# The hand-over between an attention phase and an expert phase: GpSimd's drain, the last scatters, slot bookkeeping and the first routed turn

### Which function is being tuned?

```python
x = x + xattn(ctx, layernorm(x), b, seq_len)       # 16 heads, masked keys, softmax
xn = layernorm(x)
shared = (silu(xn @ sw1) * (xn @ sw2)) @ sw3       # 256 -> 512 -> 256, every token
probs = softmax(xn @ rw + rb)                      # 8 experts
w, idx = top_k(probs, 2); w = w / sum(w)
routed = sum over the two chosen experts e of w_e * (silu(xn @ ew1[e]) * (xn @ ew2[e])) @ ew3[e]
x = x + shared + routed
```

### What does the change do?

GpSimd's drain at the end of both blocks is left out. The scatter of row 27 moves from the first phase into the second, which now scatters five rows (27 to 31). Row 28's stage is loaded in the first phase, and rows 29 and 30 get two stages of their own, so that their loads don't wait for a stage to come free. In the last step of the first phase, parts 1 to 5 of the bookkeeping of rows 28 and 29 come after that step's other work on VectorE. In the second phase the turn of the first routed tile comes after the last shared tile's gate, up and down products on TensorE (`late=True`), and so do the copies that belong to it on ScalarE and VectorE.

```diff
--- before.py
+++ after.py
@@ -267,13 +267,17 @@
         wait_for(act, self.gate_part, 3 * m)
         self.nc.scalar.activation(self.ex[:], self.diff[:], ACT.Exp).then_inc(self.exp_ready, 1)
 
-    def load_stage(self, sp, p, rows):
+    def load_stage(self, sp, p, rows, stage=None, stage_ld=None):
+        if stage is None:
+            stage, stage_ld = self.stages[:, p], self.stage_ld[p]
         for c in range(2):
-            sp.dma_start(self.stages[:, p, c], rows).then_inc(self.stage_ld[p], 16)
-
-    def scatter(self, pool, i, p, xn_rows):
+            sp.dma_start(stage[:, c], rows).then_inc(stage_ld, 16)
+
+    def scatter(self, pool, i, p, xn_rows, stage=None, stage_ld=None, loaded=None):
 
         g, J = self.nc.gpsimd, self.sh.J
+        if stage is None:
+            stage, stage_ld, loaded = self.stages[:, p], self.stage_ld[p], 32 * (i + 1)
         hold(pool, self.passed, self.scattered[p], 16 * 2 * J * i)
         hold(pool, self.passed, self.step, self.STEPS * (i + 1))
         g.tensor_copy(self.idx[p][:], self.slot_idx[:, :, bass.ds(J * (2 * i + p), J)]).then_inc(self.idx_ready, 1)
@@ -285,14 +289,14 @@
             hold(pool, self.passed, self.gate_part, 3 * i + 2)
             g.tensor_tensor(self.gates[:, 1], self.ex[:], self.gates[:, 0], ALU.mult).then_inc(self.gate_part, 1)
             hold(pool, self.passed, self.gate_part, 3 * i + 3)
-        hold(pool, self.passed, self.stage_ld[p], 32 * (i + 1))
-        g.tensor_copy(self.stages[:, p, :, :, self.sh.D], self.gates[:, :, J * p:J * p + J]).then_inc(self.gate_in, 1)
+        hold(pool, self.passed, stage_ld, loaded)
+        g.tensor_copy(stage[:, :, :, self.sh.D], self.gates[:, :, J * p:J * p + J]).then_inc(self.gate_in, 1)
         hold(pool, self.passed, self.idx_ready, 2 * i + p + 1)
         hold(pool, self.passed, self.gate_in, 2 * i + p + 1)
         for c in range(2):
             for j in range(J):
                 g.indirect_dma_start(xn_rows, bass.IndirectOffsetOnAxis(ap=self.idx[p][:, c, j:j + 1], axis=0),
-                                     self.stages[:, p, c, j, :], None).then_inc(self.scattered[p], 16)
+                                     stage[:, c, j, :], None).then_inc(self.scattered[p], 16)
 
 
 def attention_phase(nc, sh, rt, x, ctx, itok, att_b, rw, rb, out, xn_dram, slots_dram, ident, first_rows, first_w, first_split):
@@ -437,7 +441,7 @@
             for b in range(B - 4, B + 1):
                 single(b)
 
-        block = st.enter_context(nc.Block())
+        block = st.enter_context(nc.Block(no_gpsimd_drain=True))
 
         @block.sync
         def _(sp):
@@ -460,7 +464,7 @@
                 if cur and not old:
                     sp.dma_start(slots_dram[bass.ds(sh.SPARE0 + b * sh.TILE, sh.TILE), :].rearrange("(p r) d -> p (r d)", p=P),
                                  zero_rows).then_inc(spare_zeros, 16)
-                if old and (nxt or cur):
+                if old:
                     hold(sp, passed_sp, rt.scattered[p], staged)
                     sp.wait_ge(xn_st, stored)
                     rt.load_stage(sp, p, rows_of(xn_dram, old_row))
@@ -504,8 +508,6 @@
             sp.wait_ge(zero_st, 16 * (ZEROS - FIRST_ZEROS))
             sp.wait_ge(first_zeros, 16 * FIRST_ZEROS)
             sp.wait_ge(spare_zeros, 16 * sh.SPARES)
-            for p in range(2):
-                sp.wait_ge(rt.scattered[p], 16 * 2 * J * (B // 2 - 2))
             sp.wait_ge(base_st, 16 * sh.EARLY)
             sp.wait_ge(x2_st, 16 * (B - sh.EARLY))
             sp.wait_ge(xn_st, 16 * B)
@@ -594,7 +596,7 @@
                         half, step = half // 2, step + 1
                 if pair and not old:
                     pool.wait_ge(first_zeros, 16 * FIRST_ZEROS)
-                if old and (nxt or cur):
+                if old and nxt:
                     hold(pool, passed_pool, zero_st, 16 * (b - 2))
                     rt.scatter(pool, i - 2, p, slots_dram[0:sh.SPARE0, :])
 
@@ -670,7 +672,7 @@
                 b = 2 * i + p
 
                 def place(part):
-                    if old and p == 0:
+                    if old and p == 0 and cur:
                         rt.place(dve, i - 2, part)
 
                 def gated_unit(hc):
@@ -794,6 +796,9 @@
                     maximum(b + 1, 1 - p, 5)
                 if pair and p == 1:
                     rt.place(dve, i - 1, 0)
+                if not cur and old:
+                    for n in range(1, 6):
+                        rt.place(dve, i - 2, n)
 
             v.memset(zeros[:], 0.0).then_inc(zero_ready, 1)
             v.memset(q_tok[0][:].bitcast(F32), 0.0).then_inc(q_zero, 1)
@@ -1179,6 +1184,7 @@
         h_hi, h_lo = two("h_hi", [P, HC, T], F32R), two("h_lo", [P, HC, T], F32R)
         y_out = two("y_out", [P, TC, D])
 
+        spare_stage, spare_ld = two("spare_stage", [P, 2, ROW_T, sh.ROW]), two_sems(sem, "spare_ld")
         sums = two("sums", [P, 2, AHEAD + LIST])
         scratch, at = sb("scratch", [P, 1024])[:], 0
 
@@ -1246,18 +1252,15 @@
                 load(n, p, slots_dram, row,
                      (w1[bass.ds(e_d, D), :], w2[bass.ds(e_d, D), :], w3[bass.ds(e_h, HID), :]), w)
 
-            def last_rows(row):
-                i, p = row // 2, row % 2
-                wait_for(sp, rt.scattered[p], 16 * 2 * ROW_T * i)
-                rt.load_stage(sp, p, xn_dram[row * ROW_T * P:(row + 1) * ROW_T * P, :]
-                              .rearrange("(j p) d -> p j d", p=P))
+            rows_at = lambda row: xn_dram[row * ROW_T * P:(row + 1) * ROW_T * P, :].rearrange("(j p) d -> p j d", p=P)
 
             LAG = 3
 
-            for row in range(sh.B - 4, sh.B):
-                last_rows(row)
-                if row == sh.B - 3:
-                    load(1, 1, xn_dram, (sh.SHARED - 1) * T, shared_w)
+            rt.load_stage(sp, 1, rows_at(sh.B - 3), spare_stage[0][:], spare_ld[0])
+            load(1, 1, xn_dram, (sh.SHARED - 1) * T, shared_w)
+            rt.load_stage(sp, 0, rows_at(sh.B - 2), spare_stage[1][:], spare_ld[1])
+            sp.wait_ge(rt.scattered[1], 16 * 2 * ROW_T * (sh.B // 2 - 2))
+            rt.load_stage(sp, 1, rows_at(sh.B - 1))
             for p in range(2):
                 sp.wait_ge(rt.scattered[p], 16 * ROW_T * sh.B)
             sp.wait_ge(entries_ready, 1)
@@ -1281,8 +1284,14 @@
         def _(pool):
             g = nc.gpsimd
             g.iota(run_i[:], pattern=[[1, 1]], base=0, channel_multiplier=1).then_inc(run_ready, 1)
-            for row in range(sh.B - 4, sh.B):
-                rt.scatter(pool, row // 2, row % 2, slots_dram[0:sh.SPARE0, :])
+            for row in range(sh.B - 5, sh.B):
+                own = (None, None, None)
+                if row == sh.B - 3 or row == sh.B - 2:
+                    k = row - (sh.B - 3)
+                    own = (spare_stage[k][:], spare_ld[k], 32)
+                if row == sh.B - 1:
+                    own = (rt.stages[:, 1], rt.stage_ld[1], 32 * (sh.B // 2 - 1))
+                rt.scatter(pool, row // 2, row % 2, slots_dram[0:sh.SPARE0, :], *own)
             for p in range(2):
                 pool.wait_ge(rt.scattered[p], 16 * ROW_T * sh.B)
             def take_meta(i, p, w):
@@ -1382,21 +1391,26 @@
                                 m += 1
                     last.then_inc(y_done, 1)
 
-            def tile(i, p, w=T, w_before=T, w_after=T, first=False, final=False):
+            def tile(i, p, w=T, w_before=T, w_after=T, first=False, final=False, late=False):
                 before, after = ((i - 1, 1), (i, 1)) if p == 0 else ((i, 0), (i + 1, 0))
                 gate_up(i, p, 0, w)
                 if not first:
                     down(*before, w_before)
-                if not final:
+                if not final and not late:
                     turn(*after, w_after)
                 for hc in range(1, HC):
                     gate_up(i, p, hc, w)
+                if late:
+                    down(i, p, w)
+                    turn(*after, w_after)
 
             turn(0, 0, T)
             rt.count(pe, PAIR, counts)
             tile(0, 0, first=True)
-            tile(0, 1)
-            with pe.Fori(1, SINGLE // 2 - 1) as i:
+            tile(0, 1, late=True)
+            tile(1, 0, first=True)
+            tile(1, 1)
+            with pe.Fori(2, SINGLE // 2 - 1) as i:
                 tile(i, 0)
                 tile(i, 1)
             runs = SINGLE // 2
@@ -1454,15 +1468,18 @@
                                 w_part(*after, k)
                         if not first:
                             put(*before, w_before, 0 if w == T else 1)
-                        if not final:
+                        if not final and not late:
                             x_part(*after, w_after)
+                if late:
+                    put(i, p, w)
+                    x_part(*after, w_after)
 
             x_part(0, 0, T)
             rt.exponent(act, PAIR)
             a.preload_act_table(ACT.Silu)
             tile(0, 0, first=True)
```

(10 more changed lines are left out.)

### What did one profiled run look like?

How to read it: one execution, slowest core, us unless ns; L and a number is a source line. 1 busy time by engine, 2 the same in 40 slices (tenths; PEclk the granted TensorE clock), 3 DMA queues, 4 the chain that set the end, 5 groups by cost and what they waited for, 6 DMA issues and landing times. The chain is left out here.

```text
span 1692.4 us, 40708 instructions
## 1 busy us (share of the span) xinstructions
PE 1567.4 (93%) x12580; PEld 1305.0 (77%) x12580; DVE 1235.6 (73%) x2925; ACT 972.6 (57%) x1814; POOL 904.0 (53%) x1338
## 2 busy tenths in 40 slices
PE   5999999899999999989989758999999999999997
PEld 3777777777777777767777447888988888899997
DVE  6788888888888888888888754556565565656774
ACT  3765565555565555555556524555555555656774
POOL 6445666666576676666666444343443434435444
PEclk9999999999999999999999968999999999999999
DMA  5322323223232242332332446666666666657884
GB/s 213 120 76 84 125 83 125 98 91 128 81 127 91 82 136 87 115 103 81 125 100 90 138 141 192 157 148 141 164 142 156 142 141 164 145 141 175 216 225 77
DMA packets 164489, 218.56 MB, mean 129 GB/s; under 512 B 12492, under 2 KB 123596, under 8 KB 164428
## 3 DMA queue, kind: packets, MB, share of 16 engines
q1 hardware_dynamic: 136684, 181.20, 33.0%
q0 software_dynamic: 27744, 36.59, 12.8%
HBM read 141.09 MB, written 76.66 MB: 129 GB/s over the span
## 5 line engine op out<-in xcount | busy, mean ns | idle before, releaser
L1304 POOL DMA_INDIRECT out_rows<-y_out,idx x150 | 236.6, 1577 | 383.5 <-ACT y_out L1435 334.0
L659 DVE TENSOR_REDUCE negm<-s_ps 128x2 f32<-128x512 f32 x512 | 328.4, 682 | 25.8 <-PE s_ps L910 23.1
L846 ACT ACTIVATE prob<-st_ps 128x512 f32<-128x512 f32 x512 | 279.8, 603 | 39.2 <-PE st_ps L922 32.6
L858 ACT CAST k_rows<-tp 128x512 fp32r<-128x512 f32 x128 | 75.4, 589 | 190.4 <-PE tp L896 190.4
L1499 DVE TENSOR_TENSOR w_lo<-w_raw,w_hi 128x1024 fp32r<-128x1024 f32 x132 | 160.4, 1224 | 29.2 <-ACT w_hi L1424 29.2
L1380 PE MATMUL y<-w_hi,h_hi 128*128 128x256 f32 x600 | 172.1, 287 | 9.5 <-DVE h_lo L1511 9.5
L1380 PE MATMUL y<-w_hi,h_lo 128*128 128x256 f32 x600 | 170.3, 284 | 0.0
L1380 PE MATMUL y<-w_lo,h_hi 128*128 128x256 f32 x600 | 170.2, 284 | 0.0
L951 PE MATMUL ff<-fx_hi,w_hi 128*128 128x256 f32 x448 | 138.9, 310 | 31.1 <-DVE fh L683 31.1
L910 PE MATMUL s_ps<-k_rows,q_rows 64*128 64x256 f32 x1024 | 142.1, 328 | 24.3 <-DVE negm L659 21.4
L910 PEld LDWEIGHTS s_ps<-k_rows,q_rows 64*128 64x128 f32 x1024 | 87.8, 190 | 94.6 <-issue 54.4
(11 more groups left out here) (211 smaller groups left out, 4390.6 us busy)
## 6 DMA issues: line engine op xcount, KB each, us to landing
w_raw<-in_L_ffn_ew SPq DMA_DIRECT2D x129, 512.0 KB, 4.9
slot_rows<-zeros SPq DMA_DIRECT2D x43, 516.0 KB, 9.5
stages<-xn_rows SPq DMA_DIRECT2D x64, 258.0 KB, 5.0
c_in<-in_ctx SPq DMA_DIRECT2D x32, 512.0 KB, 4.2
rows<-slot_rows SPq DMA_DIRECT2D x28, 516.0 KB, 4.3
xn_rows<-xn SPq DMA_DIRECT2D x32, 258.0 KB, 2.5
x_in<-in_x SPq DMA_DIRECT2D x32, 256.0 KB, 4.5
x_res<-in_x SPq DMA_DIRECT2D x32, 256.0 KB, 2.7
```

Source lines behind the costliest of these rows:

```text
L659: v.tensor_reduce(negm[:, j, mine], s_ps[:, a * HALF:(a + 1) * HALF].rearrange("p (h s) -> p h s", h=2), AX.X, ALU.max, negate=True).then_ ...
L846: a.activation(prob[:, s % 4, cols], st_ps[:, cols], ACT.Exp).then_inc(exp_done, 1)
L1304: g.indirect_dma_start(out, bass.IndirectOffsetOnAxis(ap=idx[p][:, c:c + 1], axis=0), y_out[p][:, c, :], None, compute_op=ALU.add).then_in ...
```

### How long did it take before?

| | before |
|---|---|
| time, median of 3 | 1691.06 us (1690.99 to 1697.02) |
| the profiled execution's own time | 1694.49 us |
| its span | 1692.4 us |
| mean granted TensorE clock | 0.978 |
| TensorE busy | 1567.4 us (93%) |
| VectorE busy | 1235.6 us (73%) |
| ScalarE busy | 972.6 us (57%) |
| GpSimd busy | 904.0 us (53%) |
| TensorE busy, 975 to 990 us | 2.08 of 15 us |
| TensorE busy, 1010 to 1030 us | 12.78 of 20 us |

### What did the forecast say?

The hand-over, not TensorE's own work, was taken as the limit. Starting 7 us earlier was spent again by a chain ending about 1051 against 1049.06; the second drain (2 us) and earlier weights (1 or 2) left 1689 us, range 1680 to 1696.

### Did it help?

The kernel needs nearly the same time, 0.35% more.

| | before | after |
|---|---|---|
| time, median | 1693.11 us (1690.95 to 1699.28, 14 runs) | 1699.64 us (1695.53 to 1703.96, 14 runs) |
| ratio | | 1.0035, 95% interval 1.0022 to 1.0048 |
| span of the profiled execution | 1692.4 us | 1696.2 us |
| mean granted TensorE clock | 0.978 | 0.973 |

The change makes the kernel 0.35% slower, about 6 us. The forecast was 1689 us, range 1680 to 1696, about 2 us less than the 1691.06 us that the first three runs of the kernel before gave; with 14 runs the median before is 2 us higher.

What follows compares the result with a forecast made beforehand.

Steps and rivals of the forecast that it cites:

- the program's end: At the program's end, leaving out the second drain may give 2 us.
- The second phase starts some 7 us earlier: At the hand-over: without drain, bookkeeping and one scatter in the last attention step's chain, second phase starts some 7 us earlier.
- The fifth scatter is in front of the routed loads; they come only 3 to 4 us earlier, the weights near 1032.5: Second phase's start: about 5.9 us of scatter before routed loads; rows requested near 1021, weights ready near 1032.5.
- the stages of their own: Second phase's scatters: spare stages give back about 2 us of waits for loads.
- ScalarE, which still splits routed weights between the hidden parts, holds the shared tile: Last shared tile: TensorE waits for ScalarE's weight splits, not rows; weights to last h_lo 7.6 us, near 1040.
- Down product, turn, x split and one gate step: about 1051: After last h_lo: most of 5.75 us plus 1 to 2, then 0.9, 2.2 and 2.7 us; before, 1049.06.
- the low clock once: In the last shared tile's down product: 1 to 2 us more at the low clock.
- Earlier weights another 1 or 2 us: Routed weights arriving earlier may give another 1 or 2 us, beside the second drain's 2 us.
- one other way: At the routed turn: early weights, split doesn't hold TensorE, barrier's gain whole with the 3.5 us row wait; 1680 us.

### Why was the prediction wrong?

**The main cause.** The change saves 10 us by leaving out GpSimd's drains, and loses about 16 us by three moves of work made around it. The largest is the late turn: with the first routed tile's turn put back ahead of the shared tile's last parts the ratio to the kernel before fell from 1.0035 to 0.9988 (1690.10 us), which is 8 us, and from the start of the first split of the routed weights to that tile's second hidden part it took 13.45 us instead of 23.5. It costs this because ScalarE and VectorE still split those weights between the shared tile's hidden parts: with the turn kept late and only the splits moved behind the shared tile the ratio was 0.9986, also 8 us less. The scatter of row 27 in the second phase costs 5.6 us (put back into the first phase: ratio 1.0002). The bookkeeping behind VectorE's other work costs 2.7 us (put back: 1.0019; the times alone don't separate it from 1.0035, but in the trace the stretch to the second phase's first turn is 2.45 us shorter). With all three undone the kernel is 0.67% faster than before.

The prediction's sum beside what was measured, as changes against the kernel before, counted from the last attention step's turn of oT (the attention's output, transposed on TensorE) so that the first phase's variation drops out:

| stretch | forecast, us | measured, us |
|---|---|---|
| up to the split of the first routed weights | -3.9 | -0.7 |
| from there to the end of the routed tile's first gate and up products | +5.8 | +9.6 |
| the next tile's turn behind them | 0 | +0.4 |
| the program's end | -2 | -2.9 |
| a further gain from earlier weights | -1 to -2 | 0 |
| together | about -1.6 | +6.3 |

**"The second phase starts some 7 us earlier": right in size, its reasons only in part.** From the last attention step's turn of oT to the second phase's first turn the time fell from 24.6 to 16.8 us, 7.8 us. The prediction took part of this from the bookkeeping leaving VectorE's chain. That gave 0.8 us and cost more: put back, the same distance is 14.4 us. Before, its parts ran for the most part while VectorE waited anyway for GpSimd and TensorE; put last, they end at 978.99 us, and GpSimd, done with its last rank at 976.4, starts the second phase only at 979.57. The prediction kept only 2.5 us of the drain's 9.5 for the barrier and the bookkeeping; the barrier itself costs GpSimd nothing that the trace shows (with the drains alone left out its first instruction follows its last rank at once), while the bookkeeping holds it 3.2 us.

**"The fifth scatter is in front of the routed loads; they come only 3 to 4 us earlier, the weights near 1032.5": a step that failed, though the times look right.** The rows were requested 2.1 us earlier (1022.91 against 1024.98), and the split of the weights began at 1033.2. But in the profile after, the last attention step's turn of oT was 2.5 us earlier, which is the first phase's variation and not the change (two kernels that are the same up to there differed by 4.0 us). Counted from its turn of oT the rows were requested 0.4 us later than before, and the weights' split began 0.7 us earlier where 3.9 were forecast. The near hit of 1033.2 on 1032.5 is luck. Two terms had about their size: the scatter of row 27 cost 5.7 us in front of the weights (forecast 5.9; in the first phase it cost 1.3), and the stages of their own gave back 1.3 us where 2 were forecast: from the second phase's first turn to the weights' split it is 50.2 us with the drains alone left out and 48.9 us with the stages too. The missing term is that the drain's gain doesn't stay whole: in the kernel before that distance is 46.6 us, and with the drains alone left out it is 50.2, because the stretch from the first scatter issue to the last is 3.6 us longer.

**"ScalarE, which still splits routed weights between the hidden parts, holds the shared tile": right, and shown.** The last h_lo ended at 1040.8, forecast 1040. With only the weight splits moved behind the tile the wait for the weights left the chain and the kernel was 8 us faster than the changed one. ScalarE stood 9.6 us at the first of these splits with a finished input for its next copy behind it in the queue. The Trainium skill says of these engines in Perfetto Trace Analysis, section Tensor Engine Instruction (MATMUL, LD_WEIGHTS), that "ACT/DVE/GPSIMD are strict FIFO"; the trace agrees: the h_hi copy waited 9.8 us behind a split that it does not need. The prediction missed the first such wait, 10.7 us of ScalarE for `meta`, which comes after the scatters: TensorE stood 5.2 us there, and its granted clock was 0.50 from 1024.4 to 1028.4 us, before the weights mattered.

**"Down product, turn, x split and one gate step: about 1051": the step that failed most.** The end of that gate-up step was at 1055.46, against 1049.06 for the same work before: a loss of 6.4 us where 2 were forecast. The terms were mis-sized. The 39 products of the down product took 7.12 us (forecast: most of 5.75 and 1 to 2 more; 39 of 48 products are 4.7 us, so about 6.2). TensorE had stood 6.4 us and then twice 1.3 us before them; from 1041 to 1045.7 us its granted clock was 0.50, the 1.2 GHz level, and y products started every 0.213 us, after that 0.98 and every 0.12 us. Gate and up took 4.26 us (forecast 2.7): TensorE had stood 2.4 us at the x split, and up products, 0.23 us apart at 1052 us, were 0.43 us apart from 1052.7 to 1055.3, at a granted clock of 0.50 again. The start was 0.8 us late, and the written sum was a further microsecond under its own terms. The prediction allowed the low clock once, and the serial chain of TensorE, ScalarE, VectorE and TensorE again brought it back. The Trainium skill, in TensorE: Matmul & The Clock Gate, section What's actually happening, puts it as "the default state is throttled, and activity releases the throttle"; the trace agrees with the direction, the numbers here are the rows'.

**"Earlier weights another 1 or 2 us": had no ground.** The weights' arrival was already in the chain; taking a credit for it again moved the centre under the bound that the chain itself gave. The second drain gives 2.9 us (5.5 to 2.6 us behind the last output scatter; forecast 2).

**No way to a slower kernel was worked out.** The prediction named one other way, and it was a faster one: that the split would not hold TensorE. That the same chain could come out longer by larger terms, with the low clock at each step and a second phase that gives part of its head start back, was not named. The outcome, 0.35% slower, lies within the 0.5% either way that got a chance of 0.68, but above the range's end at 1696.

### What carries over to other kernels?

Look at a phase's end for what each engine's last instruction is: here GpSimd's drain was 9.5 us in which no engine worked, and leaving the drains of both blocks out, with nothing else changed, gave 0.6%. Work that runs while its engine waits costs little where it stands (0.8 us here); moved to "after the critical work" it may become what the next barrier or the next load waits for (3.2 us here). Compare two profiles from a common event near the change and not from the start of the span: 2.5 us of chance in the first phase hid here that the weights came hardly earlier. And when a turn or a load is put later because its data come late, follow everything that stands behind it in every in-order queue: filling TensorE's wait for rows with shared work made ScalarE, stopped at a weight that had not come, hold that very work.

### What did the runs show of the hardware that I had not expected?

- GpSimd's drain takes 9.5 us at a quiet moment (from 980.3 to 989.7 us no engine was busy and no DMA moved a byte in the kernel before), and with the drains alone left out the next block's first GpSimd instruction follows its last rank at once (975.91 and 975.88 us). At the program's end the drain is 2.9 us of the span.
- In the kernels without the drain one gap between two issues of the scatter of row 28 is 2.1 to 3.0 us (2.37 in the changed kernel, 2.08 with the drains alone left out) where the kernel before has 0.30. The DMA engines were full then (share 0.99 from 990 to 995 us in the changed kernel, where the gap lies), but nearly so they were in the kernel before (0.93 over its first 10 us of the phase), so load alone does not explain it. It stays open.
